# VectorE's scratch of the statistics and bounds in a PSUM bank, and new orders for all engines, in a convolution and WKV kernel

### What does this kernel compute?

```python
x = x + conv(gn(x))          # depthwise 3x3, 5x5, 7x7 on 32 channels each
x = x + wkv_block(gn(x))
def gn(v): ...               # 32 groups of 3 channels, over channels and pixels, no affine part
def wkv_block(x):            # x as tokens [B, 3136, 96]
    k, v, r = x @ Wk.T, x @ Wv.T, x @ Wr.T
    y = 0.5 * (wkv(k, v) + flip(wkv(flip(k), flip(v))))   # state: p = a*p + e^k*v, q = a*q + e^k
                                                          # y = (p + e^u e^k v) / (q + e^u e^k)
    h = sigmoid(r) * y
    return layernorm(h, g, b) @ Wo.T
```

### Which lines change?

1. The scratch of the second norm's statistics (`bn2`), a copy of `squares2`, part of the first norm's deviations (images 2 and 3) and the running bound `worst` lie in the PSUM bank that holds the decay column, no longer in SBUF. Where both a copy in SBUF and one in PSUM are wanted, VectorE computes the value twice. Some one-column operations are `tensor_scalar` where they were `scalar_tensor_tensor`.
2. Biases and bounds are two steps: the biases' three products and their copy no longer wait for the bounds. ScalarE's part for the variance no longer waits for the squares. A scan step may be split into its keys and its values part.
3. In image 0 VectorE weighs chunk 0, GpSimd the chunks 1 to 6.
4. All five orders are written anew. Four unread products are added (`filler.0.36-39`); the `warm` products of image 3 stand between real work, from `centre.2.5` on. The verdict on the bounds (`judge`, `flag`) is reached among the scans of image 3, not after them.

```diff
 PE_ORDER = """
-    filler.0.0-9 filler.0.30-35 mean1.0 filler.0.10-11 negated.0 filler.0.12-13 square1.0 filler.0.14-16 scales.0 filler.0.17-27
-    convolve.0.0-2 mean1.1 convolve.0.3 negated.1 convolve.0.4 transposes.0 convolve.0.5-7 square1.1
-    convolve.0.8-9 scales.1 convolve.0.10-15 parts.0.0-1 convolve.1.0 mean2.0 output.0 filler.0.28 square2.0
-    convolve.1.1 values.0.0 bias.0 keys.0.0 convolve.1.2 values.0.1 keys.0.1 values.0.2 keys.0.2 convolve.1.3
...
-    keys.3.3 centre.2.2 values.3.2 variance.2.2 values.3.3 residual.2.1 centre.2.3 project.2.1 keys.3.4
-    variance.2.3 residual.2.2 values.3.4 keys.3.5 project.2.2 values.3.5 centre.2.4 residual.2.3 variance.2.4
-    project.2.3 keys.3.6 centre.2.5 residual.2.4 variance.2.5 values.3.6 project.2.4 centre.2.6 variance.2.6
-    receptance.3.0 residual.2.5 project.2.5 receptance.3.1 warm.3.0-6 receptance.3.2-6 residual.2.6 project.2.6
-    warm.3.7-16 residual.3.0 warm.3.17-24 centre.3.0
-    residual.3.1-2 centre.3.1 variance.3.0 centre.3.2 variance.3.1-2 project.3.0 centre.3.3 variance.3.3
-    project.3.1 centre.3.4 residual.3.3 project.3.2 variance.3.4 project.3.3 centre.3.5-6 project.3.4
-    variance.3.5 breaches.3 variance.3.6 asked.3 project.3.5-6
+    filler.0.0-9 filler.0.30-32 mean1.0 filler.0.33 negated.0 filler.0.34-35 filler.0.10 square1.0 filler.0.11-12
+    scales.0 filler.0.13-25 convolve.0.0-4 mean1.1 convolve.0.5-6 negated.1 convolve.0.7 transposes.0 square1.1
+    convolve.0.8-10 scales.1 convolve.0.11-15 output.0 parts.0.0 filler.0.26 parts.0.1 convolve.1.0 mean2.0
+    convolve.1.1 square2.0 convolve.1.2-3 bias.0 keys.0.0 values.0.0 keys.0.1 values.0.1 bounds.0 keys.0.2 values.0.2
...
+    square2.3 centre.2.0 keys.3.0 bounds.3 variance.2.0 bias.3 values.3.0 keys.3.1 centre.2.1 values.3.1 residual.2.0
+    keys.3.2 variance.2.1 values.3.2 keys.3.3 project.2.0 centre.2.2 values.3.3 keys.3.4 variance.2.2 keys.3.5
+    residual.2.1 values.3.4 project.2.1 centre.2.3 values.3.5 variance.2.3 residual.2.2 project.2.2 keys.3.6
+    centre.2.4 receptance.3.0 values.3.6 variance.2.4 receptance.3.1 residual.2.3 project.2.3 warm.3.0 centre.2.5
+    warm.3.1 variance.2.5 residual.2.4 warm.3.2 project.2.4 centre.2.6 warm.3.3-5 variance.2.6 residual.2.5
+    warm.3.6-9 project.2.5 receptance.3.2 warm.3.10-11 receptance.3.3-4 warm.3.12 receptance.3.5-6 warm.3.13-17
+    residual.2.6 warm.3.18-22 project.2.6 warm.3.23-24 breaches.3 centre.3.0 variance.3.0 residual.3.0 centre.3.1-2
+    variance.3.1 residual.3.1 centre.3.3 project.3.0 variance.3.2 residual.3.2 variance.3.3 residual.3.3 centre.3.4
+    project.3.1-2 variance.3.4 centre.3.5 project.3.3 variance.3.5 centre.3.6 project.3.4 variance.3.6 asked.3
+    project.3.5-6
 """
 DVE_ORDER = """
-    prepare.0.0 split.0.0 stats1.0.0-2 spread.0.0-1 negate1.0 spread.0.2 means1.0 spread.0.3 prepare.0.1 split.0.1
-    stats1.1.0-2 spread.0.4 negate1.1 spread.0.5 add.0.0 means1.1 spread.0.6-7 projections.0 stats2.0.0 add.0.1
-    stats2.0.1 add.0.2 stats2.0.2 add.0.3-4 stats2.0.3-4 place.0.0 add.0.5 stats2.0.5 place.0.1 aggregate.0
-    means2.0 norms2.0 output.0 weights2.0 bias.0 scan.0.0 stats1.2.0 scan.0.1 stats1.2.1 sums.0.0 scan.0.2 add.1.0
-    scan.0.3-4 stats1.2.2 scan.0.5 add.1.1 scan.0.6 add.1.2 stats2.1.0 sums.0.1-2 negate1.2 sums.0.3 stats2.1.1
...
-    scan.2.13 sums.2.11 weigh.3.0 scan.3.0 scaled.2.1 weigh.3.1 scan.3.1 weigh.3.2 sums.2.12 scaled.2.2 sums.2.13
-    weigh.3.3 scan.3.2-3 scaled.2.3 weigh.3.4 sums.3.0-2 scan.3.4 weigh.3.5 scaled.2.4 scan.3.5 sums.3.3-4
-    scaled.2.5 weigh.3.6 scan.3.6 sums.3.5 scan.3.7 scaled.2.6 scan.3.8 sums.3.6 scan.3.9 sums.3.7-8 scan.3.10-11
-    sums.3.9 join.3.7 scan.3.12 join.3.8-9 sums.3.10-11 scan.3.13 scaled.3.0 join.3.10 sums.3.12 scaled.3.1-2
-    join.3.11 sums.3.13 quotient.3.12 scaled.3.3 join.3.12 quotient.3.13 join.3.13 scaled.3.4 judge.3
-    finish.3.4 flag.3 asked.3 scaled.3.5-6 finish.3.5-6
+    prepare.0.0 split.0.0 spread.0.0 stats1.0.0-2 spread.0.1 negate1.0 spread.0.2 means1.0 spread.0.3 prepare.0.1
+    split.0.1 stats1.1.0 spread.0.4 stats1.1.1-2 spread.0.5 negate1.1 spread.0.6-7 means1.1 add.0.0 projections.0
+    stats2.0.0 add.0.1-2 stats2.0.1 add.0.3 stats2.0.2 add.0.4 stats2.0.3-4 place.0.0 add.0.5 stats2.0.5 place.0.1
+    aggregate.0 means2.0 output.0 norms2.0 weights2.0 stats1.2.0 bias.0 add.1.0 stats2.1.0 weigh.0.0 scank.0.0
+    stats1.2.1 scanv.0.0 scan.0.1 bounds.0 sums.0.0 scan.0.2-3 stats1.2.2 sums.0.1-2 scan.0.4-6 negate1.2 sums.0.3-4
+    add.1.1 sums.0.5-6 means1.2 add.1.2 stats2.1.1-2 add.1.3 scan.0.7-8 add.1.4 stats2.1.3-4 add.1.5 place.1.0
...
+    weigh.3.1 scan.3.0 weigh.3.2 scaled.2.1 sums.2.12-13 weigh.3.3 scan.3.1-2 scaled.2.2 weigh.3.4 scan.3.3
+    sums.3.0-1 scaled.2.3 weigh.3.5 scan.3.4 sums.3.2 weigh.3.6 scan.3.5 scaled.2.4 scan.3.6 sums.3.3-4 scaled.2.5
+    sums.3.5 scan.3.7-8 scaled.2.6 sums.3.6-7 scan.3.9-10 sums.3.8-9 judge.3 scan.3.11 join.3.7 scan.3.12 flag.3
+    join.3.8 sums.3.10 join.3.9 sums.3.11 asked.3 scaled.3.0 join.3.10 scan.3.13 scaled.3.1 sums.3.12 join.3.11
+    scaled.3.2 quotient.3.12 sums.3.13 join.3.12 scaled.3.3 quotient.3.13 join.3.13 scaled.3.4 finish.3.4
+    scaled.3.5-6 finish.3.5-6
 """
...
         scales1_all = sb("scales1_all", [P, 2, 2 * GROUPS], F32)
-        bn2 = sb("bn2", [P, PAIRS, 6], F32)
...
         aw = decay_ps[0:C, 0:1]
+
+
+        dev1_ps = decay_ps[:, 16:16 + GROUPS]
+        squares2_ps = decay_ps[0:C, 32:32 + NB2]
+        worst = decay_ps[0:C, 48:50]
+        bn2 = decay_ps[:, 64:64 + 6 * PAIRS].rearrange("p (t s) -> p t s", s=6)
+        by_group2 = bn2.rearrange("p t (e s) -> p (t e) s", e=2)
 
         def ln_bank(n, t):
 
...
 
         def block_row(img, j):
             return ring[:, img.slot, :].rearrange("c (q i j) -> c q i j", q=PHASES, i=BI)[:, :, j, :]
+
+        def weighed_by_pool(b, o):
+
+            return b.r in WEIGHED_BY_POOL and o >= FIRST_BY_POOL
 
         def in_tail(n, t):
 
@@ -714,12 +723,14 @@
 
             def scale2(b):
 
+                act.wait_ge(s_var2, b.count(1, 1))
+                act.activation(log_var2[:, 0:1], small2[:, 1:2], ACT.Ln, bias=gn_eps[0:C, 0:1]).then_inc(s_log2, 1)
+                act.wait_ge(s_log2, b.count(2, 1))
+                act.activation(rsq2[:, 0:1], log_var2[:, 0:1], ACT.Exp, scale=-0.5).then_inc(s_rsq2, 1)
                 act.wait_ge(s_squares, b.count(1, 1))
-                act.wait_ge(s_var2, b.count(1, 1))
-                act.activation(log_var2[:, 0:1], small2[:, 1:2], ACT.Ln, bias=gn_eps[0:C, 0:1])
                 act.activation(log_var2[:, 1:], squares2[:, :], ACT.Ln, bias=tiny[:, 0:1]).then_inc(s_log2, 1)
-                act.wait_ge(s_log2, b.count(1, 1))
-                act.activation(rsq2[:, :], log_var2[:, :], ACT.Exp, scale=-0.5).then_inc(s_rsq2, 1)
+                act.wait_ge(s_log2, b.count(2, 2))
+                act.activation(rsq2[:, 1:], log_var2[:, 1:], ACT.Exp, scale=-0.5).then_inc(s_rsq2, 1)
 
             def centre_windows(a, i):
 
@@ -867,7 +878,8 @@
 
                 at = cols(chunk_in(b, o))
                 pool.wait_ge(s_ek, b.count(NCH, o + 1))
-                pool.wait_ge(s_vbias, NCH * WEIGHED_BY_POOL.index(b.r) + o + 1)
+                pool.wait_ge(s_ev, b.count(NCH, o))
+                pool.wait_ge(s_vbias, o + 1 - FIRST_BY_POOL)
                 pool.tensor_tensor(ev[0:C, at], ev[0:C, at], ek[0:C, at], ALU.mult).then_inc(s_ev, 1)
 
             def quotient(n, g):
@@ -992,12 +1004,17 @@
                 pe.wait_ge(s_sv2, b.count(1, 1))
                 pooled(small2[:, 1:2], sv2[:, :], s_var2)
 
-            def bias_and_bounds(b):
+            def biases(b):
                 pe.wait_ge(s_wg, b.count(1, 1))
+                for i in range(3):
+                    last = pe.matmul(small2[:, 4 + i:5 + i], wg[:, b.half, i * C:(i + 1) * C], negm2[:, 0:1],
+                                     start=True, stop=True)
+                last.then_inc(s_kvr, 1)
+
+            def bounds(b):
                 pe.wait_ge(s_norms, b.count(1, 1))
-                for i in range(3):
-                    pe.matmul(small2[:, 4 + i:5 + i], wg[:, b.half, i * C:(i + 1) * C], negm2[:, 0:1],
-                              start=True, stop=True)
+                if b.r == 0:
+                    pe.wait_ge(s_bias, 1)
                 for i in range(2):
                     last = pe.matmul(small2[:, 8 + 16 * i:8 + 16 * i + NB2], wabs[:, i * C:(i + 1) * C],
                                      norms[:, :], start=True, stop=True)
@@ -1041,11 +1058,11 @@
                 pe.wait_ge(s_wg, b.count(1, 1))
                 pe.wait_ge(s_ring[b.slot], b.uses(RING, 16 * GROUPS))
                 wait(pe, s_th, b.count(NCH))
-                if o > 0 and b.r in WEIGHED_BY_POOL:
-                    pe.wait_ge(s_vbias, NCH * WEIGHED_BY_POOL.index(b.r) + o)
+                if weighed_by_pool(b, o - 1):
+                    pe.wait_ge(s_vbias, o - FIRST_BY_POOL)
                 else:
```

(111 more changed lines are left out.)

128 lines of the change are left out of this document (59 added, 69 removed).

### Where does the old version spend its time?

One profiled execution on the slowest core, in us unless ns is written; L12 is line 12 of the kernel. 1 busy time (PEld: TensorE's weight loads), 2 busy tenths in 40 slices (PEclk: granted clock), 3 DMA queues, 4 the chain that ended last, 5 costly groups with the idle time before them and its releaser, 6 DMA issues. The chain is left out here.

```text
span 318.7 us, 5339 instructions; the slowest of 8 cores (315.0 to 318.7 us)
## 1 busy us (share of the span) xinstructions
PE 290.8 (91%) x1696; PEld 179.3 (56%) x1696; DVE 283.5 (89%) x441; ACT 220.6 (69%) x409; POOL 166.2 (52%) x191
## 2 busy tenths in 40 slices
PE   5999998999986899989999999999898988987993
PEld 5889985676973555547756544466332334472331
DVE  3878264999999999999999999999999999999863
ACT  4399546664965856876899597468777688855762
POOL 0052734561569694866885595737196673051100
PEclk9999999999999999999999999999999999999588
DMA  6952454004641030231130100122100010000012
GB/s 172 316 163 80 114 147 152 3 25 120 167 125 58 0 99 1 74 96 51 45 110 2 34 27 19 47 64 70 48 22 22 28 40 22 22 22 0 25 52 86
DMA packets 14914, 22.05 MB, mean 69 GB/s; under 512 B 2336, under 2 KB 11552, under 8 KB 14880
## 3 DMA queue, kind: packets, MB, share of 16 engines
q1 hardware_dynamic: 14064, 21.03, 22.5%
q10 hardware_dynamic: 816, 0.60, 0.7%
HBM read 12.00 MB, written 4.82 MB: 53 GB/s over the span
## 5 line engine op out<-in xcount | busy, mean ns | idle before, releaser
L1362 DVE TENSOR_TENSOR_SCAN states<-decay_ps,states,terms 96x448 f32<-96x448 f32 x96 | 103.9, 1126 | 0.8
L1024 PE MATMUL conv_ps<-planes,wmat_hi 128*128 128x196 f16 x576 | 78.7, 250 | 0.6 <-POOL planes L863 0.6
L1024 PE MATMUL conv_ps<-planes,wmat_lo 128*128 128x196 f16 x288 | 71.9, 250 | 0.0
L1372 DVE SCALAR_TENSOR_TENSOR states<-terms,eu,states 96x896 f32<-96x896 f32 x56 | 63.6, 1158 | 0.1
L1024 PEld LDWEIGHTS conv_ps<-planes,wmat_hi 128*128 128x128 f16 x576 | 52.9, 98 | 18.1 <-issue 16.8
L882 POOL TENSOR_TENSOR yfirst<-states 96x448 f32<-96x448 f32 x28 | 32.8, 1181 | 41.1 <-ACT states L772 23.5
L884 POOL TENSOR_TENSOR states<-states 96x448 f32<-96x448 f32 x26 | 33.2, 1278 | 34.6 <-ACT states L772 34.6
L1030 PE MATMUL v_ps<-ring,wg 96*96 96x448 f32 x80 | 41.4, 599 | 2.2 <-DVE terms L1342 1.2
L1030 PE MATMUL k_ps<-ring,wg 96*96 96x448 f32 x88 | 41.2, 550 | 0.6 <-ACT th L764 0.3
L770 ACT ACTIVATE states<-states 96x448 f32<-96x448 f32 x56 | 31.7, 566 | 10.0 <-DVE states L1372 10.0
L863 POOL TENSOR_TENSOR planes<-xwin,planes 128x496 f16<-128x496 f32 (+2 forms) x24 | 28.1, 1175 | 12.0 <-ACT planes L737 11.9
(11 more groups left out here) (141 smaller groups left out, 444.0 us busy)
## 6 DMA issues: line engine op xcount, KB each, us to landing
xpix<-in_pix_dram SPq DMA_DIRECT2D x12, 392.0 KB, 5.7
out_dram<-res SPq DMA_DIRECT2D x28, 168.0 KB, 1.9
ring<-xpix SPq DMA_DIRECT2D x42, 98.0 KB
xwin<-in_win_dram SPq DMA_DIRECT2D x4, 496.0 KB, 4.9
xwin<-in_win_dram SPq DMA_DIRECT2D x4, 480.0 KB, 4.8
xwin<-in_win_dram SPq DMA_DIRECT2D x4, 464.0 KB, 4.6
ring<-xpix ACTq DMA_DIRECT2D x6, 98.0 KB
terms<-in_taps_dram SPq DMA_DIRECT2D x1, 320.0 KB, 8.5
```

Source lines behind the costliest of these rows:

```text
L1024: last = pe.matmul(conv_ps[t % 2][:, side * PLANE:(side + 1) * PLANE], tap, view[:, bh:bh + BI, bw:bw + BJ], start=(at == 0), stop=(at == ...
L1362: dve.tensor_tensor_scan(state[:, buf(n, g), skip:size], aw.broadcast_to([C, size - skip]), pixels(term, n, g, 1, skip), first, ALU.mult, ...
L1372: dve.scalar_tensor_tensor(both, pixels(terms, n, g, pair=True), eu[:, 0:1], both, ALU.mult, ALU.add).then_inc(s_sums, 1)
```

### How long did it take before?

| | |
|---|---|
| median of 3 runs | 321.07 us (320.9 to 323.08) |
| profiled execution, its own time | 320.5 us |
| profiled execution, span of the slowest core | 318.7 us (cores: 315.0 to 318.7) |
| busy, share of the span | PE 290.8 us (91%), DVE 283.5 (89%), ACT 220.6 (69%), POOL 166.2 (52%) |
| `L1362` scans | 96 + 16 of them, 120.4 us busy, 1126 and 1068 ns each |
| `L1372` sums | 56, 63.6 us busy, 1158 ns each |
| DVE busy by the trace, 0 to 56 us, 56 to 300 us, 300 to 319 us | 33.0, 240.9, 9.6 us |
| pixel loads, issue to landing | 5.7 us (median) |

### What happened to the run time?

Run time went up by 3.0%.

The changed kernel takes 330.97 us (330.32 to 331.88), the kernel before 320.99 us beside it: a ratio of 1.0299, 95% interval 1.0256 to 1.0342. It is slower by 10 us.

The account below looks back on a forecast made before the run. VectorE was taken to bound the kernel from about 56 us on. Gains of 1.5 us (start) and 1 us (middle) less 0.5 us of loss (end) made 2 us off: 319.1 us, range 315.5 to 322.8.

Parts of the forecast that it names:

- The start: Before about 56 us: filling VectorE's 4.6 us of idle gaps, partly lost to image 2's pixel wait, gains 1.5 us.
- The middle: VectorE's nearly idle-free stretch up to 300 us: doubled operations, shorter PSUM operations and slightly better order gain 1 us.
- The scratch in PSUM: Within the middle: doubled operations add 1.7 us, two-operand operations with an operand in PSUM save an estimated 2 us.
- the two terms: In the middle: 1.7 us added by doubled operations and 2 us saved by operands in PSUM.
- The saving: In the middle: two-operand VectorE operations (702 and 305 ns on SBUF) shorten with an operand in PSUM, 2 us in all.
- The doubling: In the middle: ten doubled VectorE operations at about 0.17 us each add 1.7 us.
- The end: Behind 300 us: a similar clock fall, and the verdict's six operations (0.9 us) moved into busy time, lose 0.5 us.
- The strongest slower way that was named: Image 2's pixel wait delays biases and every exponential by 5 us, and the tail's clock falls earlier: 324 us.

### Why was the prediction wrong?

The prediction was 319.1 us, within 315.5 to 322.8; the kernel took 331.0 us.

**The cause.** The new orders let TensorE run dry at two places, ahead of image 0's keys (52 us) and ahead of image 1's bounds and biases (97 us). Its clock falls to half behind them, and VectorE, which lost next to nothing there before, then waits for TensorE. With the scratch, the doubled operations and the split steps of the changed kernel but the old orders, and with all of image 0's values weighed on GpSimd, the kernel takes 319.3 us, under the 321.0 of before; so the 11.7 us up to 331.0 belong to the orders (and the one chunk weighed on VectorE). Moving one step on VectorE, the scaling of image 1's weights, back ahead of the statistics of image 3 gives 324.5 and 325.4 us; moving the first statistics of image 2 behind the copy of the biases gives 324.4 to 327.5 us; both give 322.2 and 324.6 us. So these two late steps, with the half clock behind them, are the main cause: they make 6 to 9 of the 11.7 us.

With both moves, the fastest core takes 312.7 us, as with the old orders; the 3 to 5 us that are left are stops that only some cores have. Three of eight fall to half clock between 220 and 242 us, which none does with the old orders, and spend 34.8 or 35.9 us instead of 31.8 in image 2's second direction. One more, the second slowest, falls at 91 us behind a wait of 1.80 us for GpSimd's windows, and spends 37.8 us instead of 30.5 to 33.0 in the stage from image 0's second direction to image 1's first scan. Such waits of 1.76 us or more came at 91 us on 14 of 24 cores in the three runs with image 2's statistics moved, and on one of 24 in the three with them in their new place. The changed kernel has the fall behind 220 us too, on four cores, the slowest among them: that direction takes 35.9 us on it. Which of the reordered steps brings on that fall was not tried and stays open.

**The start: 1.5 us of gain forecast.** The first statistics of image 2 stand ahead of the copy of the biases, and the wait for image 2's pixels there was foreseen and came: 3.33 us on the slowest core, the copy at 52.69 us. The step that failed was to price it as VectorE's idle time alone. TensorE has nothing else to do while the biases are held back. On the cores where its wait was 0.39 to 0.85 us the clock held, and image 0's second direction began at 79.8 to 80.7 us instead of 83.5 to 84.2: a gain of some 4 us, more than forecast. On the three where it was 1.42 to 2.21 us the clock went to 0.50 for up to 10 us, and the same point came at 82.5 to 86.8 us. The metric takes the slowest core.

The Trainium skill, "TensorE: Matmul & The Clock Gate", section "What's actually happening", says that the array's clock is passed at half rate by default and in full only once the array has been busy, and that an idle stretch brings the half rate back. The traces agree: the three cores with the longest waits are the three that fell, and no other. In two more runs with this order of steps the ten cores that waited 1.10 to 2.45 us fell, and the six that waited at most 0.66 us did not.

**The middle: "only VectorE's own work counts", 1 us of gain forecast.** This step failed on every core. VectorE was called the bound because it was busy 39.32 of 40 us in the middle; but it was busy only as long as TensorE fed it. In the stage from image 0's second direction to image 1's first scan it is now busy 32.5 of 35.9 us on the fastest core, where it was busy 28.8 of 29.1. The scaling of image 1's weights went from 0.36 to 2.75 us, since its new place meets a row of GpSimd operations, and TensorE waited 3.6 us instead of 1.2 and fell to half clock; behind that VectorE waited 3.04 us for image 3's group means. With nine unread products put into TensorE's wait, and the weights still 2.52 us long, the stage shortened by 2.8 us, some 0.4 of it since one product fewer stood ahead of the means; with the weights early, by 4.8 us. So the half clock costs about half, the late weights the other. The fall alone had cost nothing before: seven of eight cores fell at 97 us then, and the stage took 29.1 us on those that fell for 6.8 us and 29.2 us on the one that did not.

For the long scaling, the Trainium skill, "SBUF — State Buffer", section "Who interferes with whom", states that VectorE's `tensor_scalar` can enter a mode that uses the port pair shared with GpSimd, and that whichever issues first holds it for the whole instruction while the other is fully blocked. The trace agrees in direction, with 2.75 us where 0.36 are needed, and shows more than one instruction's wait: the scaling starts at 96.84 us beside a GpSimd operation of 1.13 us and ends at 99.59, behind three more. On all eight cores it ends 0.16 to 0.17 us behind the last of the four, and takes 1.66 to 2.77 us as it began later or earlier.

**The scratch in PSUM: 1.7 us added, 2 us saved forecast.** With the old orders the kernel took 0.9963 of the time before, 1.2 us off, where the two terms make 0.3. The saving was sized right: the placing of the statistics fell from 702 to 409 ns, and by the rows of all these operations 2.0 us went. The doubling was sized too small: 2.9 us came by the rows of the changed kernel's slowest core. The 171 ns assumed hold for six of the ten; in the place of each of the other four, one operation of 223 ns, stand two of 472 and 230 ns. By the rows VectorE has more to do, not less, so that the gain of this part is not the one that was forecast, and its nearness is luck; the split of biases and bounds came with it and was not tried apart.

**The end: a similar fall of the clock, 0.5 us of loss forecast.** The clock fell in the tail on eight cores instead of four, and the stage from image 3's second direction took 44.6 to 46.0 us after and 43.3 to 46.7 before: 1.2 us more in the mean of the cores, 2.1 us less on the slowest. With the unread products of the tail in blocks the clock fell on two cores only and the kernel, with both moves, took 325.0 us, no less than with them spread. This term is no large part of the miss.

**The range.** The strongest slower way that was named, the pixel wait with an earlier fall of the clock in the tail, 324 us, foresaw the first wait and lacked the half clock behind it; it lacked the stop at 97 us and the fall behind 220 us wholly. The distance from fastest to slowest core went from 3.7 to 9.3 us; a range drawn from one core's rows holds none of that.

### What carries over to other kernels?

Ahead of each in-order step that feeds the matrix engine, ask what that engine has left to do if the step is late: where TensorE waited 2.1 to 2.2 us at 52 us, VectorE came to image 0's second direction 4.5 to 7 us later than on the cores where it waited under 0.9 us. Then ask who will wait for that engine while it is slow: the same 6.8 us at half clock cost VectorE nothing in one order and 3 us in the other. Put a step that waits for a transfer behind the short copies and scalings that others wait for, and keep those clear of GpSimd's rows of operations. If unread products are there to hold the clock, they belong in the wait itself: with the same nine products spread among real ones behind the wait the clock fell on eight cores, with them in a block at the wait on one.

### What was not expected of the hardware?

- A wait of TensorE of 0.85 us was passed over and one of 1.42 us was followed by half clock, in the same place of the same execution (five cores and three); in the same place of two other executions waits of 1.10 and 1.11 us were followed by it. Elsewhere the clock fell after less: at 220 us on core 4, in the run with both moves, it fell with TensorE busy 1.57 of 2 us and 2.00 of 2 ahead of that, and on five other cores, with the same waits of 0.42 to 0.44 us, it did not.
- A VectorE operation of 0.36 us took 2.75 us beside four GpSimd operations in a row, and 0.78 us where it began one GpSimd operation earlier, ahead of a gap of 0.14 us.
- The clock's fall in the last stage could be taken from six of eight cores with 0.3 us of gain in that stage, in the mean, and none in the kernel's time.
